# First experts' inner products and router as three rounded products of split operands, the second layer's edge tables issued earlier, neighbour sums in equal halves

## The edit

In the first experts, w1 and the router's weights are split into a high part (ScalarE rounds to fp32r) and a low part (VectorE subtracts), and so is the transposed x, straight from PSUM. Each product is then made as w high by x high, w low by x high and w high by x low, over two and three node tiles of 126 columns (252 and 378 columns). The split parts of w1 stand in three sets; the splitting of a later chunk is placed among the gelus and the weighings. The router's logits are made transposed (9 rows by the nodes) in the same three parts and turned back afterwards. The ladder's steps on VectorE, and the loads and round trips on the queue, take a new order: the w2 load no longer stands behind the load of the last routing weights, and the second round trip stands ahead of the third and fourth of these. In the second attention layer the first head product goes ahead of the last group's targets, and its sum on VectorE ahead of the last group's weighing; part of the relation tables' arithmetic goes forward to the stage before. The neighbour sum uses two products of 314 columns. Tiles get other places in memory, and semaphore counts are shifted to match.

```diff
...
-EVEN_N = N + N % 2
+TW = P + P % 2
+MIDDLE = BANK - 2 * TW
+SETS = 3
+SPLITS1 = FK + 1
+BIASES = 2
+HALF_N = (N + 1) // 2
+HALF_MM = HALF_N + HALF_N % 2
...
+            w1_parts = [[sb(f"w1_{part}_{b}", [128, K, 128], f32r, g) for part in ("hi", "lo")] for b in range(SETS)]
+            gate_parts = [sb(f"gate_{part}", [128, K, NE + 1], f32r, g) for part in ("hi", "lo")]
...
+        halves_of = lambda q: slot(q).rearrange("p (b c) -> p b c", c=BANK)[:, :, 0:HALF_N]
+        in_halves = lambda sums, k: sums[:, k, :].rearrange("p (b c) -> p b c", b=2)
+        ps_middle = lambda q, t0, t1: slot(q)[:, MIDDLE + t0 * TW:MIDDLE + t1 * TW].rearrange("p (t c) -> p t c", c=TW)
...
             def load_next_pair(i):
-                sp.wait_ge(act_done, 1 + 3 * (i - 1))
+                sp.wait_ge(split_lo, 1 + 3 * (i - 1))
                 load_pair(fw1[i % 2], w1v, i, ld_f1[i % 2])
...
+            load_next_pair(2)
             through_dram(1, v_dram.rearrange("(t p) -> p t", p=P), v_col[:, :], vch[:, :], v_dram.rearrange("(c t) -> c t", t=BC))
             sp.wait_ge(comb_turned, 1)
             sp.dma_start(comb_dram, combT).then_inc(comb_stored, 16)
 
             load_comb(0)
             load_comb(1)
-            load_next_pair(2)
-            load_comb(2)
             load_next_pair(3)
-            load_comb(3)
-            sp.wait_ge(evw_ready, 1)
             sp.dma_start(fw2[:, 0:FK, :], w["L0_ffn_w2"].rearrange("e f d -> (e f) d").rearrange("(c p) d -> p c d", p=128)).then_inc(ld_f2, 16)
             through_dram(2, mat_dram, S[:, BC:BC + 2, :].rearrange("p a b -> p (a b)"),
                          ml[:, :, :], mat_dram.rearrange("(a c) m -> a c m", a=1))
+            load_comb(2)
+            load_comb(3)
             through_dram(3, rho_dram.rearrange("(a c) m -> a c m", a=1), rhoo[:, :, :],
                          rin[:, :, :].rearrange("p a b -> p (a b)"), rho_dram)
             through_dram(4, green_dram.rearrange("r (c t) -> c r t", t=BC), green[:, :, :], feats[0:2, :], green_dram)
 
-            sp.wait_ge(act_done, FK + 1)
+            sp.wait_ge(evw_ready, 1)
+            sp.wait_ge(act_done, FK + BIASES)
...
-            for g in range(len(GROUPS2)):
-                exps2(g)
+            def w1_high(to, raw_part):
+                step.do(act.activation(to, raw_part, ACT.Copy))
+                act.sem_inc(split_hi, 1)
+
+            def chunk_high(c):
+                act.wait_ge(ld_f1[c // 3 % 2], 32 * (c // 6 + 1))
+                w1_high(w1_parts[c % SETS][0][:, :, :], fw1[c // 3 % 2][:, :, (c % 3) * 128:(c % 3 + 1) * 128])
+
+            exps2(0)
+            exps2(1)
+            act.wait_ge(ld_gate, 64)
+            w1_high(gate_parts[0][:, :, :], gate_sb[:, :, :])
+            chunk_high(0)
+            exps2(2)
...
             for t in range(T):
                 root(var_ready, STD_BEFORE[2] + t + 1, rstd[:, t:t + 1], t5[:, 0, t:t + 1])
-                evict("turn3", 1 + t % 2, t // 2, xT[:, :, t * P:(t + 1) * P],
-                      slot(1 + t % 2)[:, 0:K * 128].rearrange("p (k c) -> p k c", k=K)[:, :, 0:P], xT_ready)
+                act.wait_ge(full[1 + t % 2], BEFORE["turn3"][1 + t % 2] + t // 2 + 1)
+                step.do(act.activation(xT_hi[:, t, :, 0:TW],
+                                       slot(1 + t % 2)[:, 0:K * 128].rearrange("p (k c) -> p k c", k=K)[:, :, 0:TW], ACT.Copy))
+                act.sem_inc(xT_ready, 1)
+                if t < 2:
+                    chunk_high(t + 1)
+            act.wait_ge(full[3], BEFORE["route1"][3] + 1)
+            step.do(act.activation(lgT.rearrange("p (t c) -> p t c", c=P), ps_middle(3, 0, T)[0:NE + 1, :, 0:P], ACT.Copy))
+            act.sem_inc(free[3], 1)
+            act.sem_inc(act_done, 1)
             act.wait_ge(full[2], BEFORE["route1"][2] + 1)
             step.do(act.activation(b1T[:, :], slot(2)[:, 0:FK], ACT.Copy))
             act.sem_inc(free[2], 1)
 
             def gelus(c, b, k):
                 act.wait_ge(full[b], BEFORE["inner1"][b] + 1 + k)
-                step.do(act.activation(hT[:, c, :], slot(b)[:, 0:N], ACT.Gelu_apprx_tanh, bias=b1T[:, c:c + 1]))
+                step.do(act.activation(hT[:, c, :].rearrange("p (t c) -> p t c", c=P), ps_middle(b, 0, T)[:, :, 0:P],
+                                       ACT.Gelu_apprx_tanh, bias=b1T[:, c:c + 1]))
                 act.sem_inc(free[b], 1)
                 act.sem_inc(act_done, 1)
 
             gelus(0, 0, 0)
+            chunk_high(3)
             router(1)
-            gelus(1, 1, 0)
-            act.wait_ge(full[3], BEFORE["route1"][3] + 2)
-            step.do(act.activation(combT[:, :].rearrange("p (t c) -> p t c", c=P), psT(3)[0:NE, :, 0:P], ACT.Copy))
-            act.sem_inc(free[3], 1)
-            act.sem_inc(comb_turned, 1)
-            for c in range(2, FK):
...
+                    chunk_high(c + 3)
+                if c == 2:
+                    act.wait_ge(full[3], BEFORE["route1"][3] + 3)
+                    step.do(act.activation(combT[:, :].rearrange("p (t c) -> p t c", c=P), psT(3)[0:NE, :, 0:P], ACT.Copy))
+                    act.sem_inc(free[3], 1)
+                    act.sem_inc(comb_turned, 1)
 
 
             KH = K // 2
...
                 act.activation(gcn_hi[:, k:k + 2, :], wgcn[:, k:k + 2, :], ACT.Copy).then_inc(split_hi, 1)
             for k, (q, n) in enumerate(GCN_SUM):
                 act.wait_ge(full[q], BEFORE["gcn_sum"][q] + n + 1)
-                act.activation(sum_hi[:, k, :], slot(q)[:, 0:N], ACT.Copy).then_inc(xT_ready, 1)
+                act.activation(in_halves(sum_hi, k), halves_of(q), ACT.Copy).then_inc(xT_ready, 1)
...
-            def agg2():
-                for i in range(T):
...
+            def agg2(i):
+                q = (3, 0)[i % 2]
+                base = BEFORE["heads2"][q] + (1 if q == 0 else 0)
+                dve.wait_ge(full[q], base + i // 2 + 1)
...
             weigh2(0)
             maxima2(2)
             weigh2(1)
+
+            def w1_low(n, to, raw_part, high):
+                dve.wait_ge(split_hi, n)
+                do(tt(to, raw_part, high.bitcast(f32), ALU.subtract))
+                dve.sem_inc(split_lo, 1)
+
+            def chunk_low(c):
+                high, low = w1_parts[c % SETS]
+                w1_low(c + 2, low[:, :, :], fw1[c // 3 % 2][:, :, (c % 3) * 128:(c % 3 + 1) * 128], high[:, :, :])
+
+            def tile_low(t):
+                q = 1 + t % 2
+                dve.wait_ge(xT_ready, XT_TURNED[2] + t + 1)
+                do(tt(xT_lo[:, t, :, 0:TW], slot(q)[:, 0:K * 128].rearrange("p (k c) -> p k c", k=K)[:, :, 0:TW],
+                      xT_hi[:, t, :, 0:TW].bitcast(f32), ALU.subtract))
+                free_slot(q)
+                dve.sem_inc(xlo_ready, 1)
+
+            w1_low(1, gate_parts[1][:, :, :], gate_sb[:, :, :], gate_parts[0][:, :, :])
+            chunk_low(0)
+            agg2(0)
             weigh2(2)
-            agg2()
+            for i in range(1, T):
+                agg2(i)
+                tile_low(i - 1)
             do(dve.memset(small_left, 0.0))
             do(dve.memset(small_right, 0.0))
             dve.sem_inc(layer_done, 1)
+            tile_low(T - 1)
+            chunk_low(1)
+            chunk_low(2)
...
             for b in range(2):
                 in_list(b, b)
             dve.wait_ge(ld_gate, 64)
-            dve.wait_ge(full[3], BEFORE["route1"][3] + 1)
+            chunk_low(3)
+            dve.wait_ge(full[3], BEFORE["route1"][3] + 2)
             route(1, slot(3)[0:P, 0:T * 16].rearrange("p (t c) -> p t c", c=16), True)
             dve.sem_inc(comb_ready, 1)
+            chunk_low(4)
             for b in range(2):
...
 
             spectral = spectral_steps()
-            for c in range(FK):
+
+            def weigh_chunk(c):
                 i = c // 3
-                dve.wait_ge(act_done, c + 2)
+                dve.wait_ge(act_done, c + 1 + BIASES)
                 dve.wait_ge(combw_loaded[i % 2], 64 * (i // 2 + 1))
                 do(tt(hT[:, c, :], hT[:, c, :], combw[i % 2][c % 3][:, :], ALU.mult))
                 dve.sem_inc(inner_done, 1)
-                for _ in range(3):
+
+            def spectral_part(n):
+                for _ in range(n):
                     next(spectral, None)
+
+            for c in (5, 6, 7):
+                spectral_part(8 if c < 7 else BC - 16)
+                chunk_low(c)
+            for c in range(4):
+                weigh_chunk(c)
+            spectral_part(1)
+            for c in range(4, FK):
+                if c + 4 < FK:
+                    chunk_low(c + 4)
+                weigh_chunk(c)
+                spectral_part(2)
             for _ in spectral:
...
             for k, (q, n) in enumerate(GCN_SUM):
                 dve.wait_ge(xT_ready, XT_TURNED[4] + k + 1)
-                do(tt(sum_lo[:, k, :], slot(q)[:, 0:N], sum_hi[:, k, :].bitcast(f32), ALU.subtract))
```

(172 more changed lines are left out.)

79 lines of the change are left out of this document (29 added, 50 removed).

## What the kernel has to compute

```python
# layer 0: two graph attention layers, then experts on the normalized rows
x = x + gat_two_layers(layernorm(x))
xn = layernorm(x)                                    # 625 x 768
v = clip(xn @ v_w + v_b, -3, 3)                      # spectral branch: a ladder over 625 nodes
feats = green_diag(-2 + v - 1j)
logits = xn @ gate_w + gate_b                        # 768 x 8, the router
comb = top2_weights(softmax(logits))                 # 625 x 8
h = gelu(einsum('nd,edf->nef', xn, w1) + b1)         # 8 experts x 192 = 1536 inner columns
ffn = einsum('ne,ned->nd', comb, einsum('nef,efd->ned', h, w2) + b2)
x = x + ffn + bk_scale * (clip(feats) @ out_w + out_b)
# layer 1: relational graph network, W_rel of 34 relations, then a neighbour sum and W_gcn
h1 = relations(layernorm(x)) + layernorm(x) @ W_root + b_rgcn
out = (A_norm @ h1) @ W_gcn + b_gcn                  # A_norm: 625 x 625 neighbour counts
x = x + out
x = x + experts2(layernorm(x))
```

## The kernel as it stood

| what | before |
| --- | --- |
| time, median of 3 | 1473.46 us (1468.92 to 1476.24) |
| profiled execution, its own time | 1474.48 us |
| span of its records | 1472.6 us |
| mean granted TensorE clock | 0.95 |
| PE busy | 1339.3 us, 91% |
| DVE busy | 937.2 us, 64% |
| ACT busy | 542.8 us, 37% |
| share of the chain that ended last on PE | 68% |

### Its profile

One profiled execution on the slowest core, in us unless ns is written; L12 is line 12 of the kernel. 1 busy time (PEld: TensorE's weight loads), 2 busy tenths in 40 slices (PEclk: granted clock), 3 DMA queues, 4 the chain that ended last, 5 costly groups with the idle time before them and its releaser, 6 DMA issues.

```text
span 1472.6 us, 22361 instructions
## 1 busy us (share of the span) xinstructions
PE 1339.3 (91%) x7399; PEld 1081.9 (73%) x7399; DVE 937.2 (64%) x2135; ACT 542.8 (37%) x636; POOL 643.8 (44%) x569
## 2 busy tenths in 40 slices
PE   7988598969999997999999999999999889989991
PEld 5765597545755557999999999999967569556660
DVE  8966899776337345565656565666258875467663
ACT  1011566231210024455554545455247651223330
POOL 7026777776766504432433343243178720121102
PEclk9999789979899997999999999999999999999995
DMA  7940000020370215878777777877589862347625
GB/s 184 81 119 6 1 2 2 2 65 1 64 238 4 67 53 215 299 251 303 264 273 268 271 273 267 291 268 286 145 265 342 257 198 65 119 129 212 197 95 181
DMA packets 112658, 243.83 MB, mean 166 GB/s; under 512 B 30397, under 2 KB 52090, under 8 KB 112492
## 3 DMA queue, kind: packets, MB, share of 16 engines
q1 hardware_dynamic: 77628, 136.46, 30.5%
q0 software_dynamic: 22432, 72.27, 17.3%
q10 hardware_dynamic: 12528, 34.22, 6.0%
HBM read 202.05 MB, written 45.31 MB: 168 GB/s over the span
## 4 chain that ended last, share of the span: by engine, by line
PE 68%; DVE 15%; DMA 7%; ACT 3%; POOL 3%; issue 3%; ACTq 1%; DVEq 0%; POOLq 0%; SPq 0%
PE PS L2600 24%; PE PS L2510 6%; PE PS L2557 5%; PE PS L2803 4%; PE PS L2305 4%; PE PS L2814 3%; PE PS L2590 3%; PE PS L2482 2%; PE PS L2454 2%; PE PS L2771 2%; DMA zg<-z_dram,grow 2%; DMA raw<-in_L_gnn_W_rel 2%; PE PS L2343 2%; PE PS L2409 2%; DVE mlo L2063 2%
## 5 line engine op out<-in xcount | busy, mean ns | idle before, releaser
L814 POOL DMA_INDIRECT xg<-xn_dram,xrow x70 | 116.1, 1658 | 325.2 <-DVEq L1490 272.5
L2600 PE MATMUL PS<-whi,xhi 128*128 128x384 f32 x840 | 221.2, 344 | 1.0 <-ACTq L1072 1.0
L2600 PE MATMUL PS<-whi,xlo 128*128 128x384 f32 x840 | 214.5, 336 | 0.0
L2600 PE MATMUL PS<-wlo,xhi 128*128 128x384 f32 x840 | 212.9, 334 | 0.0
L1281 DVE TENSOR_TENSOR wlo<-raw,whi 128x2304 fp32r<-128x2304 f32 x68 | 175.2, 2576 | 39.6 <-ACTq L1055 34.0
L1053 ACT ACTIVATE whi<-raw 128x2304 fp32r<-128x2304 f32 x68 | 145.0, 2133 | 19.5 <-DMA raw<-in_L_gnn_W_rel 10.6
L2600 PEld LDWEIGHTS PS<-wlo,xhi 128*128 128x128 f32 x840 | 152.1, 188 | 0.0
L2600 PEld LDWEIGHTS PS<-whi,xlo 128*128 128x128 f32 x840 | 151.5, 188 | 0.0
L2600 PEld LDWEIGHTS PS<-whi,xhi 128*128 128x128 f32 x840 | 148.2, 189 | 1.3 <-issue 1.3
L1281 DVE TENSOR_TENSOR xlo<-PS,xhi 128x768 fp32r<-128x768 f32 x70 | 67.0, 958 | 123.0 <-ACTq L1064 118.1
L782 POOL DMA_INDIRECT evwb<-inv_dram,idxb x80 | 110.6, 1382 | 30.6 <-issue 22.4
(11 more groups left out here) (437 smaller groups left out, 2497.8 us busy)
## 6 DMA issues: line engine op xcount, KB each, us to landing
raw<-in_L_gnn_W_rel SPq DMA_DIRECT2D x68, 1152.0 KB, 7.6
z_dram<-xn ACTq DMA_DIRECT2D x70, 384.0 KB, 5.8
wroot<-in_L_ffn_w SPq DMA_DIRECT2D x12, 576.0 KB, 5.2
y_dram<-yb ACTq DMA_DIRECT2D x17, 384.0 KB, 3.6
pre<-in_L_ffn_w SPq DMA_DIRECT2D x9, 576.0 KB, 5.1
gw<-in_L_gnn_W SPq DMA_DIRECT2D x2, 2304.0 KB, 26.9
fw<-in_L_ffn_w SPq DMA_DIRECT2D x8, 576.0 KB, 5.9
fw<-in_L_ffn_w SPq DMA_DIRECT2D x1, 4608.0 KB, 19.1
```

The lines of the kernel that those rows point to most:

```text
L814: pool.indirect_dma_start(xg[b][j][:, :], None, xn_dram, bass.IndirectOffsetOnAxis(ap=xrow[:, b, j:j + 1], axis=0)).then_inc(x_gathered[b] ...
L2600: mm = pe.matmul(slot(q)[:, s * BANK:s * BANK + HALF], a[:, k, :], wt[:, k, s * HALF:(s + 1) * HALF], start=(k == 0 and part == 0), stop=( ...
```

## Measured

New time over old: 0.9898, so faster.

The changed kernel takes 1455.55 us (median of 4 runs, 1451.72 to 1460.68) against 1472.91 us before (4 runs). The ratio is 0.9898 with a 95% interval of 0.9866 to 0.9929: 17.4 us less by the medians. The ratio is not the quotient of the two medians (0.988): it stands for about 15 us, and its interval for 10 to 20. The profiled execution took 1451.72 us, near the low end, so its span shows a larger difference (1449.9 against 1472.6 us).

What follows compares the result with a forecast made beforehand. Where the change acts, TensorE's own work was taken to set the end. The terms 13 + 9 + 4 + 3 + 2 - 5 made about 26 us less, so 1447 us, range 1435 to 1461.

Steps and rivals of the forecast that it cites:

- The rounded products: First experts' chunks: 36 rounded products come to about 5.4 us instead of 6.5, so twelve chunks save about 13 us.
- The router and the clock: Router and first two chunks: the wide moving operand, where rows show slower products, should give about 9 us more.
- The wait: Chunk 8's low part on VectorE stands behind the second DRAM round trip, queued just behind w2's load: 5 us of waiting.
- The first head product: Second attention layer: it no longer waits for the last targets, some 4 us saved before the 324.5 us mark.
- the table arithmetic moved forward: Relation tables' work moved to the stage before: perhaps 2 us saved.
- The neighbour sum: Its 60 pairs: two halves of 314 columns at 145 ns each, 3.4 us less.
- The rival: Chunks all at 8.75 us, the 19 us load wholly exposed, nothing gained elsewhere: about 1498 us; slower given 0.02.

## Review

### Why the prediction was right in direction and range, and where the sum missed

**The outcome.** The forecast was 26 us less; 17.4 us were measured, inside the stated range. In the two profiled executions the difference up to the end of the neighbour sum is 18.8 us, from three places: 6.7 us up to the transpose of the last node tile ahead of the experts, 9.3 us from there to the first outer product (91.4 to 82.1 us), and 3.1 us in the neighbour sum. The three come to 19.1; what TensorE does between the outer products and the neighbour sum took 0.3 us more. Behind the neighbour sum, where the two kernels run the same work, the profiled executions differ by another 3.9 us, and that stretch alone takes 248.6 to 253.1 us in the profiled executions of kernels that do not differ there.

**The main cause of the gain: TensorE's own work in the experts' stage is shorter, and about half of what that saved went into one wait.** The router with the first two chunks became 9.3 us shorter, and the other ten chunks, which follow, about 12 us; but a new wait of TensorE ahead of chunk 8 and the slow chunk behind it took 11.7 us back. The ten chunks with the wait therefore end where they did (66.2 us before, 66.1 after), and the 9.3 us that the stage kept are as many as the router and the first two chunks gave.

**The rounded products.** The prediction priced a chunk of 36 rounded products at 5.4 us; it measured 5.3 us against 6.5 us for the full-float chunk. Ten chunks came to about 53 us instead of 65. Put back to full-float products in ten chunks with nothing standing in their way, the stretch from the last transpose to the outer products grew from 71.4 to 80.9 us. This step was right, with some luck in one price: it took at most about 130 ns for a product of 252 columns from a pair of products of 512 and 114 columns, which says nothing of 252. The trace has 118 ns.

**The router and the clock.** The prediction gave about 9 us to the wide moving operand of the router and to the faster first chunks, and about 2 us more to these two chunks as their share of the twelve; from the last transpose to chunk 2, with the turns of the lists counted in both, 25.2 us became 15.9, and 0.7 us more went ahead of that transpose: 10 us where 11 were forecast. TensorE's timeline before, from that transpose (367.39) over the router (368.03) and chunk 1 (381.94) to chunk 2 (392.57) and the first outer product (458.80):

```profile
367.39 0.80 PE L2490 MATMUL PS<-ident,xn 125*128 125x125 f32 x6
368.03 8.47 PE L2503 MATMUL PS<-gate_sb,xT 128*125 128x9 f32 x60
...
381.94 8.82 PE L2510 MATMUL PS<-xT,fw 128*128 128x512 f32 x24
...
392.57 7.61 PE L2510 MATMUL PS<-xT,fw 128*128 128x512 f32 x26
...
458.80 11.55 PE L2557 MATMUL PS<-fw,hT 128*125 128x384 f32 x35 [0.99 <-ACTq L1034]
```

After, the transpose and the start of chunk 2, behind which the turns of the lists (1.9 us) come later:

```profile
360.74 0.80 PE L2575 MATMUL PS<-ident,xn 125*128 125x125 f32 x6
...
374.79 1.91 PE L2592 MATMUL PS<-xT_hi,w_hi 128*128 128x252 f32 x12
```

The counts x26 and x35 are cut off by the stretch that was read. The prediction spoke only of slower products; the reason is now shown. The old router's 60 instructions of 9 columns took 8.3 us, the granted clock fell to 0.50 behind them, and chunk 1 took 8.75 us. With the same 60 added to the changed kernel they took 8.46 us, the clock fell to 0.50 again, chunk 0's rest and chunk 1 took 2.9 us more, and the stretch up to the outer products grew from 82.1 to 93.7 us. With products of 252 columns the clock stays at 1.00.

**The wait: the step that was mis-sized.** The prediction saw that chunk 8's low part stands behind a round trip through DRAM that is issued just behind the 4.6 MB load of w2, and counted 5 us. TensorE stood for 10.1 us, and the chunk behind the wait ran at a mean clock of 0.76 and took 6.9 us instead of 5.3: 11.7 us in all. The 5 us came without a working, so it cannot be said which part of the wait they left out. What set its end: the write of 1.6 KB was over only when the load had landed (21.9 us after its issue), 4.5 us after TensorE had finished chunk 7, and reading back, the ladder's next steps and the low part took 5.6 us more. The write took 10.70 us. With the w2 load issued behind that trip it took 1.34 us, TensorE's wait fell to 1.3 us, and the kernel took 1446.25 us. That this is near the forecast of 1447 us is in part luck, since the sum had counted 5 us of waiting. In the kernel before the write stood behind the same load too, but was issued 17.1 us after it, near its landing, and took 2.0 us. Putting the load on another engine's queue changed nothing (write 10.39 us, kernel 1455.93 us): the last w1 pieces, still ahead of the write in its own queue, then needed up to 23.1 us to land beside w2.

**How the wait and the products act together.** TensorE does not set the end of this wait, so the faster the chunks ahead of it, the longer it is: 4.1 us with full-float chunks, 10.1 us with rounded ones. Chunk 8 starts 58.7 and 58.1 us after the last transpose in the two, so the time hardly depends on the chunks. With the wait in place the rounding of ten chunks shortens the stretch by 6.0 us, without it by 9.5.

**The first head product: a term with the wrong reason.** The prediction gave 4 us to the first head product no longer waiting for the last targets, and 2 us to the table arithmetic moved forward. It is the other way round. From the first targets (the transposes ahead of the first head product) to the end of the last head product it took 46.3 us before, 45.4 in the changed kernel, and 45.9 with the old order put back, and the kernel with the old order took 1452.25 us, not more than the changed one. The early product takes 9.2 us, at a mean clock of 0.72, instead of about 7.3. From the attention sums' transposes to the first targets, where VectorE had been at the table arithmetic, 8.8 us became 5.1. That the moved arithmetic is the cause is read from the traces; no kernel with it put back was run. The waits of TensorE, before and after:

```profile
PE PS L2460 <- DVEq L1686: 5.0, 1, 5.0
```

```profile
PE PS L2545 <- DVEq L1725: 1.2, 1, 1.2
```

For the two terms together 6 us were forecast, and 4.7 us came of them (3.8 and 0.9). The 6.7 us up to the last transpose hold 1.3 us more from ahead of both, where the profiled executions of the changed kernels differ by 5 us among themselves, and 0.7 us from the first parts of chunk 0 and the router.

**The neighbour sum.** Two products of 314 columns were estimated at 145 ns each, 3.4 us less in all; they took 148 ns and saved 3.1 us. This was right, and it arrived at the end, since TensorE ran this stage without a gap before and after.

**The rival.** A kernel slower than before needed chunks at the rate of the slow chunk all through and 19 us of exposed load. The clock was 1.00 in the steady chunks (390 to 408.7 us), and 11.7 us were lost to the wait. So of the 8.6 us by which the forecast was too large, 6.7 us are this wait and its slow chunk.

**What stays open.** Whether the small write waited for what stood ahead of it in its own queue or for w2 in the engines is not told apart: with the load on another queue, w1's last piece, w2 and the write all ended between 413.9 and 414.5 us. Small gathers on a third queue beside w2 landed 4 us later than without it, not 9. The stretch behind the outer products also differs by several microseconds between executions of kernels that do not differ there (105.8 to 112.8 us from the first outer to the first relation product), and of the 10.7 us that the moved load saved in its stretch, the profiled execution kept 0.9 us at its end, though the medians kept 9.3. In part that is the choice of execution: it was the slowest of its four (1450.84 us), and the changed kernel's the fastest of its four (1451.72). That scatter was not traced.

### What to carry to other kernels

Before TensorE's work is made shorter, look for waits whose end it does not set: a small round trip behind a large load ended here when the load landed, and what was saved ahead of it turned into waiting. Issue a short, awaited transfer ahead of a long one that is wanted later; here one line's place was worth 9 us, on top of the 17 that the whole change brought. The same order can be harmless in another place: before the change the small write came late enough behind the load to take 2.0 us. Very narrow products cost more than their own time: the clock fell under full occupancy and made what followed slower.

### What the runs showed of the hardware

- A write of 1.6 KB took 1.3 to 1.9 us with no large load in flight and 9.8 to 10.7 us when it was issued 11 to 13 us behind 4.6 MB, from its own queue or from another engine's. In every kernel with the load ahead of the write, the one before the change too (2.0 us), the write was over within about 1 us of the load's landing.
- Products in fp32r at the full clock: 174 ns for 384 columns, 148 ns for 314, 118 ns for 252, and 5.3 us for 18 of 378 and 18 of 252 columns together; 126 columns took 112 ns behind 128 columns of weights and 60 ns behind 9; the full-float form of that chunk takes 6.4 us in 24 instructions.
- The granted clock fell to 0.50 during products of 9 columns, with PE shown busy all the time, and stayed at 1.00 through products of 126 and 252 columns in the same place.
